# Two binarized 3x3 convolutions with batch norm: box sums of the second phase by three shifted products on TensorE

## The chip, the cores and the metric

The kernel runs on the eight cores of one Trainium2 chip. There is one launch, and the cores exchange nothing. The metric is the device time in microseconds of the slowest core, from one call of the program. Three runs of the kernel before took 438.64, 438.72 and 438.87 us; the median is 438.72 us.

## The reference

```python
def binary_block(x, w1, w2, ...):                # x: 32 x 256 x 28 x 28, w: 256 x 256 x 3 x 3
    a1  = alpha * (sign((x - beta)/alpha) + beta)
    out = batchnorm(conv3x3(a1, sign(w1 - mean) * alpha_w + mean), g1, b1) + x
    x1  = pos1 * relu(out) - neg1 * relu(-out)
    a2  = alpha * (sign((x1 - beta)/alpha) + beta)
    out = batchnorm(conv3x3(a2, binarize(w2)), g2, b2) + x1
    return pos2 * relu(out) - neg2 * relu(-out)
```

The padding is one pixel of zeros. A binarized weight is a sign times a factor of its output channel plus the mean of that channel. So each convolution is a product of signs, plus the channel's mean times the sum of all inputs in the 3x3 window. That second term, the same for all output channels but for a factor, is the box sum: the sum over 256 channels and over three rows and three columns around each pixel. Terms that depend on which taps fall on the padding are added with nine masks.

## The kernel before, in words

**Shares.** Each core computes the whole first convolution (all 256 channels, all 32 images), so that its batch norm needs no exchange, and 32 of the 256 output channels of the second. The 32 images are taken in eight quads of four. In a second-phase tile the 128 partitions are four images by 32 channels, and the 784 pixels are two halves of 14 rows (392 columns), one PSUM bank each.

**First phase** (to about 240 us). TensorE multiplies signs by packed weights; ScalarE and VectorE unpack; a matmul with a selection matrix sums the channels of a quad (`channel_sums`, line 470, the matmul is line 496); ScalarE copies that sum to `sums`; GpSimd adds three rows and three columns (`box_sums`, line 1272) into `box[:, g]`. Statistics follow.

**Second phase** (about 265 to 415 us). The three compute engines walk one list of 44 steps m, a step for each image and twelve behind, written out by hand on each engine (line 649 on TensorE, 1205 on VectorE, 1387 on GpSimd). Quad g starts at m = 6 + 4 g; its four steps are called 0 to 3. For an image, TensorE spreads the box sums and masks of the first convolution over the channels (`spread`, line 510) and, for three images in four, adds the input half by an fp32 identity product (`finish_input`, line 573); VectorE normalizes both halves (`normalize`, line 1068); GpSimd adds the input to the other half (`add_input`, line 1366); ScalarE takes signs twice for each half (lines 780 and 782); VectorE takes the larger of the two (`larger_sign`, line 1081) into `q`. In the fourth image VectorE adds the input half itself (`add_upper`, line 1076).

For a quad, TensorE makes channel sums of `q` at step 0. In this phase the three rows of the window are already summed by it: it multiplies three shifted views into the bank `term[:, 0]`, so only the three columns are left to add. VectorE copies the bank to `vert` at step 1 (`copy_channel_sums2`, line 1102). GpSimd adds column pairs into `hor` at step 2 (line 1288) and the third column into `box[:, g]` at step 3 (line 1291), each after its `add_input`. For the last quad VectorE makes both additions (`last_box_sums`, lines 1108 and 1109). TensorE multiplies `q` by the signs of the second weights in pieces (`products2`, line 602), into banks of which three are used in turn, and closes a quad with `spread2` (line 609) at step 1 of the next quad: for each half r a product of the masks (line 616) and one of the box sums (line 618), both with the weights `place2` and 64 contracted rows, partitions 0 to 63 for r = 0 and 64 to 127 for r = 1. VectorE copies the bank out at step 2 (`copy_z2`, line 1096) and takes its statistics at step 3 (`statistics2`, line 1119). The last quad is closed in two calls, one for each half, and its statistics are taken from the banks.

Then follow the second batch norm (a product of two columns with a small matrix, line 681), the last elementwise pass on all engines and the stores.

Semaphores that matter here: `chan_done` (TensorE, channel sums ready), `chan_copied` (copied to `vert` or `sums`), `box_ready` (box sums of a quad ready), `z2_done` (a quad closed by `spread2`), `first_done` (the first half of the last quad), `z2_copied`, `fin_term` and `fin_used` (bank of the first convolution's terms filled and used), `q2_ready` (signs of an image ready).

Of the kernel before, what the change touches and what calls it, by code (L numbers as in the profile page):

```python
# [16 lines left out]
IMAGES, CHANNELS, SIDE = 32, 256, 28  # L17
# [3 lines left out]
TAPS, KERNEL = 9, 3  # L21
FAN = CHANNELS * TAPS
ROWS = SIDE // 2
TILE = ROWS * SIDE
QUAD = 128 // OWN
QUADS = IMAGES // QUAD


PAD_ROWS, PAD_COLS, COL0 = SIDE + 2, SIDE + 2, 2
PLANE = PAD_ROWS * PAD_COLS  # L30
SLOT = HALVES * PLANE + 4
SUMS, BAND = (ROWS + 2) * PAD_COLS, ROWS * PAD_COLS
# [12 lines left out]
START = 6  # L45
# [36 lines left out]
def binary_resnet_block(nc, x, w1, w2, params, ident16, rows16, const32, out):  # L82
# [5 lines left out]
    with ctx:  # L88
# [15 lines left out]
        box = sb("box", [128, QUADS, TILE], fp16)  # L104
        place = sb("place", [128, QUAD, HALVES, 128], bf16)
        place2 = sb("place2", [128, 128], bf16)
        D2 = sb("D2", [128, 128], bf16)
        sums = sb("sums", [128, SUMS], fp16)
        vert = sb("vert", [128, BAND + 4], fp16)
        hor = sb("hor", [128, ROWS, SIDE], fp16)  # L110
# [81 lines left out]
        term = ctx.enter_context(nc.psum_tensor("term", [128, 2, 512], fp32))  # L192
# [14 lines left out]
        def band(flat, start):  # L207

            return flat[:, start:start + BAND].rearrange("p (r c) -> p r c", c=PAD_COLS)[:, :, 0:SIDE]

        def window(n, h, tap, r):
            return band(q[:, n % Q_SLOTS, :], h * PLANE + (ROWS * r + tap // KERNEL) * PAD_COLS + COL0 - 1 + tap % KERNEL)
# [16 lines left out]
        def z2_bank(g, r):  # L229

            k = 2 * g + r
            if k == 2 * QUADS - 1:
                return prod[:, 1, 0, :]
            return prod[:, 2, k % 3, :] if k % 3 < 2 else term[:, 1, :]
# [182 lines left out]
        def _(pe):  # L417
# [191 lines left out]
            def spread2(g, halves=(0, 1)):  # L609
                if g == 0:  # L610
                    pe.wait_ge(masks_loaded, 16)
                pe.wait_ge(box_ready, QUADS + g + 1)
                for r in halves:
                    part = slice(64 * r, 64 * r + 64)
                    flat = masks[part, :, :].rearrange("p r c -> p (r c)")
                    nc.tensor.matmul(z2_bank(g, r)[:, 0:TILE], place2[part, :], flat, start=False, stop=False,  # L616
                                     skip_group_check=True)
                    last = nc.tensor.matmul(z2_bank(g, r)[:, 0:TILE], place2[part, :], box[part, g, :], start=False,
                                            stop=True, skip_group_check=True)
                last.then_inc(z2_done if 1 in halves else first_done, 1)  # L620

            pe.wait_ge(c16_loaded, 16)
# [250 lines left out]
        def _(dve):  # L873
# [4 lines left out]
            def link(ins):  # L878

                steps[0] += 1  # L880
                ins.then_inc(small_step, 1)
                dve.wait_ge(small_step, steps[0])
# [215 lines left out]

            def copy_channel_sums2(g):
                dve.wait_ge(chan_done, QUADS + g + 1)  # L1100
                dve.wait_ge(box_ready, QUADS + g)
                copy(vert[:, 0:BAND], term[:, 0, 0:BAND]).then_inc(chan_copied, 1)  # L1102

            def last_box_sums():

                left = COL0 - 1
                dve.wait_ge(chan_copied, 2 * QUADS)
                link(tt(hor[:, :, :], band(vert, left), band(vert, left + 1), ALU.add))
                tt(box[:, QUADS - 1, :].rearrange(rc, c=SIDE), hor[:, :, :], band(vert, left + 2),
                   ALU.add).then_inc(box_ready, 1)  # L1110

            def statistics2(g):
                if g < QUADS - 1:
# [91 lines left out]
            for m in range(IMAGES + 3 * QUAD):  # L1205
                g, step = (m - START) // QUAD, (m - START) % QUAD
                if 0 <= m - 3 < IMAGES:
                    larger_sign(m - 3)
                if m < IMAGES:
                    normalize(m, 0)  # L1210
                if step == 0 and 0 <= g < QUADS:
                    own_branch(g)
                if step == 1 and 0 <= g < QUADS:
                    copy_channel_sums2(g)
                    if g == QUADS - 1:
                        last_box_sums()
                if step == 2 and 0 <= g - 1 < QUADS - 1:
                    copy_z2(g - 1)
                if m < IMAGES and upper_by_vector(m):
                    add_upper(m)  # L1220
                if step == 3 and 0 <= g - 1 < QUADS and m < IMAGES:
                    statistics2(g - 1)
                if m < IMAGES:
                    if upper_by_vector(m):
                        dve.wait_ge(upper_added, m // QUAD + 1)
                    normalize(m, 1)
                if step == 0 and 0 <= g < QUADS:
                    own_maxout(g)
                if step == 3 and 0 <= g - 1 < QUADS and m >= IMAGES:
                    statistics2(g - 1)  # L1230
# [16 lines left out]
        def _(pool):  # L1247
# [21 lines left out]
                    last = copy(D2[:, at:at + hi - lo], tappart[:, 0, :, :].rearrange("p a t -> p (a t)")[:, lo:hi])  # L1269
                last.then_inc(rows_ready, 1)  # L1270

            def box_sums(k, part=None):

                g, step, left = k % QUADS, 3 * k if k < QUADS else 2 * QUADS + k - 2, COL0 - 1
                if part in (None, 0):
                    pool.wait_ge(chan_copied, k + 1)
                if k >= QUADS and part == 0:

                    pool.wait_ge(fin_term, 2 * QUAD * (k - QUADS + 1))
                if k < QUADS:  # L1280
                    tt(vert[:, 0:BAND], sums[:, 0:BAND], sums[:, PAD_COLS:PAD_COLS + BAND], ALU.add).then_inc(pool_step, 1)  # L1281
                    pool.wait_ge(pool_step, step + 1)
                    tt(vert[:, 0:BAND], vert[:, 0:BAND], sums[:, 2 * PAD_COLS:2 * PAD_COLS + BAND],
                       ALU.add).then_inc(pool_step, 1)
                    pool.wait_ge(pool_step, step + 2)
                if part in (None, 1):

                    tt(hor[:, :, :], band(vert, left), band(vert, left + 1), ALU.add).then_inc(pool_step, 1)
                    pool.wait_ge(pool_step, step + 3)
                if part in (None, 2):  # L1290
                    tt(box[:, g, :].rearrange(rc, c=SIDE), hor[:, :, :], band(vert, left + 2),
                       ALU.add).then_inc(box_ready, 1)

                    pool.wait_ge(box_ready, k + 1)

            def edge_values():

# [64 lines left out]
            def add_input(m):  # L1362
                slot = m % V_SLOTS
                pool.wait_ge(half_loaded[0][m % X_SLOTS], 16 * (m // X_SLOTS + 1))
                pool.wait_ge(fin_used, 2 * m + 1)
                tt(late[:, slot, 0, :], late[:, slot, 0, :], xs[:, m % X_SLOTS, 0, :], ALU.add).then_inc(x_added, 1)  # L1366
# [17 lines left out]
            tt(edge_strip, edge_all[:, 0:2], edge_all[:, 2:4], ALU.add).then_inc(strips_ready, 1)  # L1384
            pool.wait_ge(group_done, GROUPS * IMAGES)
            nc.gpsimd.memset(D_flat, 0.0).then_inc(cleared, 1)
            for m in range(IMAGES + 3 * QUAD):
                g, step = (m - START) // QUAD, (m - START) % QUAD
                if m < IMAGES:
                    add_input(m)  # L1390
                if step and 0 <= g < QUADS - 1:
                    box_sums(QUADS + g, step - 1)
            pool.wait_ge(final_ready, 1)
            for g in LINE_BY_POOL:
                pool.wait_ge(normal_ready, ON_VECTOR.index(g) + 1)
# [81 lines left out]
```

## Time and profile before

| what | value |
|---|---|
| median of three runs | 438.72 us |
| profiled execution, slowest core | 438.6 us |
| its span, first to last instruction of core 3 | 436.8 us |
| spans of the eight cores | 433.6 to 436.8 us |
| VectorE busy | 394.5 us, 90% |
| TensorE busy (matmul) | 366.1 us, 84% |
| ScalarE busy | 349.4 us, 80% |
| GpSimd busy | 157.9 us, 36% |
| mean granted TensorE clock by core | 0.946 to 0.956 |

The profiled execution stands 1.8 us above its span (438.6 against 436.8) and 0.1 us below the median. Busy shares are averages over phases with different limits, so they do not say what bounds the second phase; for that one reads the busy time in stretches of it, and what ended the waits.

### The profile page before, as it was taken

The numbers are of one execution on the slowest core, as the hardware profiler recorded it, in microseconds if no ns is written. First come the engines' busy times: TensorE is split into PE (matmuls) and PEld (weight loads), VectorE is DVE, ScalarE is ACT, GpSimd is POOL, SyncE is SP. The second block draws the span as 40 slices with busy tenths as digits, with TensorE's granted clock in tenths as the row PEclk, the third lists the DMA queues.
The fourth block names the chain that finished last, engine by engine and source line by source line (L and its number), as shares of the span: only waits on it lengthen the run. The fifth ranks groups of instructions, "written<-read, shape, count | busy, mean of one in ns | idle before, by whom it ended". The sixth has DMA issues, their size and how long they took to land. (4 is left out here: it accounts for less than half of the span.)

```text
span 436.8 us, 8402 instructions; the slowest of 8 cores (433.6 to 436.8 us)
## 1 busy us (share of the span) xinstructions
PE 366.1 (84%) x3233; PEld 188.2 (43%) x3233; DVE 394.5 (90%) x620; ACT 349.4 (80%) x463; POOL 157.9 (36%) x184
## 2 busy tenths in 40 slices
PE   0189899899999999999999624879989989898963
PEld 0045445455555554545545312234444444444431
DVE  4579989999999999999999987599999999999686
ACT  1898988789899998989977435889889899899055
POOL 7005730440400304006052404437566475565022
PEclk9999989999999999999999965589999999999968
DMA  7978232424334233232070023767867768650006
GB/s 207 341 199 289 83 140 75 147 75 148 94 129 149 95 127 136 91 144 75 2 221 2 1 31 83 248 186 223 251 186 231 216 173 257 210 164 21 2 37 257
DMA packets 19293, 62.75 MB, mean 144 GB/s; under 512 B 3206, under 2 KB 4022, under 8 KB 19126
## 3 DMA queue, kind: packets, MB, share of 16 engines
q1 hardware_dynamic: 18678, 61.92, 44.6%
q8 instruction: 25, 0.41, 0.4%
q10 hardware_dynamic: 576, 0.30, 0.3%
q14 instruction: 14, 0.11, 0.1%
HBM read 55.79 MB, written 3.21 MB: 135 GB/s over the span
## 5 line engine op out<-in xcount | busy, mean ns | idle before, releaser
L558 PE MATMUL prod<-q,w1t 128*128 128x392 f16 (+3 forms) x1152 | 199.2, 330 | 0.7 <-ACT w1t L802 0.7
L558 PEld LDWEIGHTS prod<-q,w1t 128*128 128x128 f16 x1152 | 109.7, 98 | 83.5 <-issue 12.4
L1366 POOL TENSOR_TENSOR late<-late,xs 128x784 f32<-128x784 f32 x32 | 61.3, 1914 | 72.7 <-DVE late L1068 72.7
L780 ACT ACTIVATE q<-late,small 128x784 f16<-128x784 f32 x64 | 66.4, 1037 | 15.5 <-DVE q L1081 7.2
L1068 DVE SCALAR_TENSOR_TENSOR late<-conv,small,prod 128x784 f32<-128x784 int16 x64 | 64.9, 1020 | 8.2 <-PE prod L510 8.1
L743 ACT ACTIVATE late<-late 128x784 f32<-128x784 f32 x64 | 54.7, 855 | 18.2 <-DVE late L987 17.6
L987 DVE SCALAR_TENSOR_TENSOR late<-term,small,conv 128x784 f32<-128x784 f32 x60 | 61.7, 1028 | 6.4 <-PE term L510 6.4
L782 ACT ACTIVATE w1t<-late,small 128x784 f16<-128x784 f32 x64 | 65.9, 1029 | 0.0
L980 DVE TENSOR_TENSOR conv<-conv,late 128x1568 int16<-128x1568 int16 x64 | 65.0, 1015 | 0.1
L972 DVE SCALAR_TENSOR_TENSOR late<-late,prod 128x784 int16<-128x784 int16 x64 | 61.7, 964 | 2.9 <-ACT late L738 2.7
L738 ACT ACTIVATE late<-prod 128x784 int16<-128x784 f32 x64 | 52.5, 820 | 10.8 <-PE prod L558 10.6
L1281 POOL TENSOR_TENSOR vert<-sums 128x420 f16<-128x420 f16 x8 | 7.2, 906 | 144.4 <-ACT sums L762 144.4
L702 ACT ACTIVATE q<-xs,small 128x1568 f16<-128x1568 f32 x32 | 54.0, 1689 | 0.0
L573 PE MATMUL prod<-xs,c 128*128 128x392 f32 x96 | 44.2, 589 | 9.7 <-DVE late L1068 9.0
L602 PE MATMUL prod<-q,w2t 128*32 128x378 f16 (+3 forms) x792 | 37.7, 327 | 1.5 <-DVE conv L1096 1.5
L1081 DVE TENSOR_TENSOR q<-q,w1t 128x1568 f16<-128x1568 f16 x32 | 37.0, 1155 | 0.5 <-ACT w1t L782 0.5
L972 DVE SCALAR_TENSOR_TENSOR conv<-conv,prod 128x784 int16<-128x784 int16 x32 | 30.9, 966 | 0.3 <-ACT conv L738 0.3
L738 ACT ACTIVATE conv<-prod 128x784 int16<-128x784 f32 x32 | 26.1, 815 | 5.8 <-PE prod L558 5.3
L573 PEld LDWEIGHTS prod<-xs,c 128*128 128x128 f32 x96 | 18.7, 217 | 27.5 <-DVE late L1068 16.6
L510 PE MATMUL prod<-box,place 64*128 64x392 f16 x132 | 23.7, 369 | 7.8 <-DVE late L1068 4.0
L602 PEld LDWEIGHTS prod<-q,w2t 128*32 128x32 f16 x792 | 19.1, 96 | 14.7 <-issue 3.3
L510 PEld LDWEIGHTS prod<-box,place 64*128 64x128 bf16 x132 | 6.1, 95 | 35.4 <-issue 19.4
(222 smaller groups left out, 384.0 us busy)
## 6 DMA issues: line engine op xcount, KB each, us to landing
xs<-x SPq DMA_DIRECT2D x32, 784.0 KB, 4.4
xs<-x SPq DMA_DIRECT2D x64, 392.0 KB, 4.8
conv<-late SPq DMA_DIRECT2D x32, 98.0 KB, 4.3
out<-conv SPq DMA_DIRECT2D x8, 392.0 KB, 2.8
conv<-w SPq DMA_DIRECT2D x6, 384.0 KB, 9.0
conv<-w SPq DMA_DIRECT2D x1, 1152.0 KB, 18.6
c<-const ACTq DMA_DIRECT2D x1, 192.0 KB, 10.9
box<-rows SPq DMA_DIRECT2D x2, 85.8 KB
```

The costliest lines, as they stand in the source:

```text
L558: last = nc.tensor.matmul(prod[:, i, r, 0:TILE].rearrange(rc, c=SIDE)[:, part[0], part[1]], w1c[:, GROUP_CHUNKS * i + c, :], window(n, h, ...
L573: nc.tensor.matmul(prod[:, 1, r, 0:TILE], ident32, xs[:, m % X_SLOTS, 1, TILE * r:TILE * r + TILE], start=True, stop=False)
L602: last = nc.tensor.matmul(z2_bank(g, r)[OWN * j:OWN * j + OWN, 0:TILE].rearrange(rc, c=SIDE)[:, part[0], part[1]], w2t[:, h, tap, :], wind ...
L738: nc.scalar.activation(to.rearrange("p (r c) -> p r c", r=2), prod[:, i, :, 0:TILE], ACT.Copy, scale=1.0 / PACK).then_inc(upper_ready, 1)
L743: nc.scalar.activation(z[:, o, :], z[:, o, :], ACT.Square, accum_out=zsq[:, o, n:n + 1]).then_inc(squared, 1)
L780: nc.scalar.activation(inner(m)[:, o, :, :], late[:, slot, o, :].rearrange(rc, c=SIDE), ACT.Sign, bias=bias_sign[:, o:o + 1], scale=scale_ ...
L782: last = nc.scalar.activation(other_sign[:, m % 2, o * PIX:(o + 1) * PIX], late[:, slot, o, :], ACT.Sign, bias=bias_sign[:, o:o + 1], scal ...
L972: stt(to.rearrange("p (r c) -> p r c", r=2), up.rearrange("p (r c) -> p r c", r=2), -PACK, prod[:, i, :, 0:TILE], ALU.mult, ALU.add).then_ ...
L980: tt(whole, whole, hl[:, n % 2, i - 1, :, :].rearrange("p o f -> p (o f)"), ALU.add).then_inc(ready, 1)
L987: stt(z[:, o, :].rearrange("p (r c) -> p r c", r=2), stat_bank(n)[:, :, 0:TILE], boxval[:, o:o + 1], conv[:, n, o, :].rearrange("p (r c) - ...
L1068: stt(late[:, slot, o, :].rearrange("p (r c) -> p r c", r=2), conv[:, m, o, :].rearrange("p (r c) -> p r c", r=2), scale[:, o:o + 1], prod ...
L1366: tt(late[:, slot, 0, :], late[:, slot, 0, :], xs[:, m % X_SLOTS, 0, :], ALU.add).then_inc(x_added, 1)
```

## The change

In the second phase nobody adds the three columns ahead of `spread2`. The matmul of the box sums becomes three, each with a view of the channel sums shifted by one column (28 of each 30 elements), all into the same bank. `spread2` waits for the copy instead of the box sums. The copies of two quads in a row go to different buffers, `vert` for even quads and `sums` for odd ones; a copy waits until the `spread2` of two quads earlier is done. `last_box_sums` and GpSimd's part of the step list go. The first phase keeps its box sums on GpSimd.

```diff
+        def row_sums(g):
+            return sums if g % 2 else vert
 
             def spread2(g, halves=(0, 1)):
                 if g == 0:
                     pe.wait_ge(masks_loaded, 16)
-                pe.wait_ge(box_ready, QUADS + g + 1)
+                pe.wait_ge(chan_copied, QUADS + g + 1)
+                rows3 = row_sums(g)
                 for r in halves:
                     part = slice(64 * r, 64 * r + 64)
                     flat = masks[part, :, :].rearrange("p r c -> p (r c)")
                     nc.tensor.matmul(z2_bank(g, r)[:, 0:TILE], place2[part, :], flat, start=False, stop=False,
                                      skip_group_check=True)
-                    last = nc.tensor.matmul(z2_bank(g, r)[:, 0:TILE], place2[part, :], box[part, g, :], start=False,
-                                            stop=True, skip_group_check=True)
+                    for right in range(KERNEL):
+                        last = nc.tensor.matmul(z2_bank(g, r)[:, 0:TILE].rearrange(rc, c=SIDE), place2[part, :],
+                                                band(rows3[part, :], COL0 - 1 + right), start=False,
+                                                stop=right == KERNEL - 1, skip_group_check=True)
                 last.then_inc(z2_done if 1 in halves else first_done, 1)
...
             def copy_channel_sums2(g):
                 dve.wait_ge(chan_done, QUADS + g + 1)
-                dve.wait_ge(box_ready, QUADS + g)
-                copy(vert[:, 0:BAND], term[:, 0, 0:BAND]).then_inc(chan_copied, 1)
-
-            def last_box_sums():
-
-                left = COL0 - 1
-                dve.wait_ge(chan_copied, 2 * QUADS)
-                link(tt(hor[:, :, :], band(vert, left), band(vert, left + 1), ALU.add))
-                tt(box[:, QUADS - 1, :].rearrange(rc, c=SIDE), hor[:, :, :], band(vert, left + 2),
-                   ALU.add).then_inc(box_ready, 1)
+                if g < 2:
+                    dve.wait_ge(box_ready, QUADS)
+                else:
+                    dve.wait_ge(z2_done, g - 1)
+                copy(row_sums(g)[:, 0:BAND], term[:, 0, 0:BAND]).then_inc(chan_copied, 1)
...
                 if step == 1 and 0 <= g < QUADS:
                     copy_channel_sums2(g)
-                    if g == QUADS - 1:
-                        last_box_sums()
...
-            for m in range(IMAGES + 3 * QUAD):
-                g, step = (m - START) // QUAD, (m - START) % QUAD
-                if m < IMAGES:
-                    add_input(m)
-                if step and 0 <= g < QUADS - 1:
-                    box_sums(QUADS + g, step - 1)
+            for m in range(IMAGES):
+                add_input(m)
```

GpSimd's `box_sums` is cut to its first-phase form, with the same four additions in the same order.

## Rows read from the trace of the kernel before

**Rows 1.** Busy time in 17 us of the second phase: window, its length, PE, PEld, DVE, ACT, POOL busy (instructions), clock, DMA
```profile
349.00:366.00 17.00, 15.79 (x225) 7.41 (x224) 17.00 (x21) 15.15 (x17) 10.05 (x6) 1.00 0.73 216
```

**Rows 2.** The chain that ended last, in order of time: start us, us, what
```profile
400.42 0.96 DVE conv L1096 x2
...
414.10 0.58 DVE zst L1119
```

**Rows 3.** VectorE in order of time, second phase: start us, us, instruction
```profile
328.84 0.58 DVE L1102 CAST vert<-term 128x420 f16<-128x420 f32 x1
...
334.51 1.06 DVE L1081 TENSOR_TENSOR q<-q,w1t 128x1568 f16<-128x1568 f16 x1
...
339.20 1.00 DVE L1081 TENSOR_TENSOR q<-q,w1t 128x1568 f16<-128x1568 f16 x1
...
344.17 0.97 DVE L1081 TENSOR_TENSOR q<-q,w1t 128x1568 f16<-128x1568 f16 x1
...
346.50 1.02 DVE L1068 SCALAR_TENSOR_TENSOR late<-conv,small,prod 128x784 f32<-128x784 int16 x1
...
385.98 1.08 DVE L1081 TENSOR_TENSOR q<-q,w1t 128x1568 f16<-128x1568 f16 x1
...
397.48 0.58 DVE L1102 CAST vert<-term 128x420 f16<-128x420 f32 x1
```

**Rows 4.** GpSimd in order of time, one quad; in brackets the idle time before and what ended it
```profile
332.87 1.87 POOL L1366 TENSOR_TENSOR late<-late,xs 128x784 f32<-128x784 f32 x1 [1.94 <-DVE late L1068]
334.69 1.58 POOL L1288 TENSOR_TENSOR hor<-vert 128x392 f16<-128x392 f16 x1
336.69 1.85 POOL L1366 TENSOR_TENSOR late<-late,xs 128x784 f32<-128x784 f32 x1 [0.41 <-DVE late L1068]
338.50 0.86 POOL L1291 TENSOR_TENSOR box<-hor,vert 128x392 f16<-128x392 f16 x1
```

**Rows 5.** TensorE in order of time, the same quad and the start of the next
```profile
339.38 1.55 PE L573 MATMUL prod<-xs,c 128*128 128x392 f32 x4 [1.11 <-DVE late L1068]
...
343.11 0.33 PE L616 MATMUL prod<-masks,place 64*128 64x392 f16 x1
343.11 0.33 PE L616 MATMUL term<-masks,place 64*128 64x392 f16 x1
343.28 0.33 PE L618 MATMUL prod<-box,place 64*128 64x392 f16 x1
...
343.54 1.58 PE L573 MATMUL prod<-xs,c 128*128 128x392 f32 x4
345.05 0.34 PE L510 MATMUL prod<-box,place 64*128 64x392 f16 x2
```

**Rows 6.** TensorE in order of time, the end of the second phase
```profile
401.42 3.12 PE L602 MATMUL prod<-q,w2t 128*32 128x392 f16 x72 [1.51 <-DVE conv L1096]
404.37 2.30 PE L496 MATMUL term<-q,sel 128*32 128x420 f16 x48
406.61 0.34 PE L616 MATMUL prod<-masks,place 64*128 64x392 f16 x2
...
407.04 3.11 PE L602 MATMUL term<-q,w2t 128*32 128x392 f16 x72
...
411.09 0.34 PE L616 MATMUL term<-masks,place 64*128 64x392 f16 x1
...
411.52 2.11 PE L602 MATMUL prod<-q,w2t 128*32 128x378 f16 x48
```

**Rows 7.** VectorE in order of time, the end of the second phase
```profile
401.29 1.60 DVE L1081 TENSOR_TENSOR q<-q,w1t 128x1568 f16<-128x1568 f16 x1
...
404.39 0.98 DVE L1081 TENSOR_TENSOR q<-q,w1t 128x1568 f16<-128x1568 f16 x1 [0.55 <-ACT w1t L782]
...
407.93 0.38 DVE L1109 TENSOR_TENSOR box<-hor,vert 128x392 f16<-128x392 f16 x1
```

**Rows 8.** GpSimd, its last instruction of the second phase
```profile
401.19 0.87 POOL L1291 TENSOR_TENSOR box<-hor,vert 128x392 f16<-128x392 f16 x1
```

More of the change, by code:

```diff
@@ L1270, in rows2, with box_sums @@
                 last.then_inc(rows_ready, 1)
[L1272 to L1294, printed above, removed]
+            def box_sums(g):
+                left = COL0 - 1
+                pool.wait_ge(chan_copied, g + 1)
+                tt(vert[:, 0:BAND], sums[:, 0:BAND], sums[:, PAD_COLS:PAD_COLS + BAND], ALU.add).then_inc(pool_step, 1)
+                pool.wait_ge(pool_step, 3 * g + 1)
+                tt(vert[:, 0:BAND], vert[:, 0:BAND], sums[:, 2 * PAD_COLS:2 * PAD_COLS + BAND],
+                   ALU.add).then_inc(pool_step, 1)
+                pool.wait_ge(pool_step, 3 * g + 2)
+                tt(hor[:, :, :], band(vert, left), band(vert, left + 1), ALU.add).then_inc(pool_step, 1)
+                pool.wait_ge(pool_step, 3 * g + 3)
+                tt(box[:, g, :].rearrange(rc, c=SIDE), hor[:, :, :], band(vert, left + 2), ALU.add).then_inc(box_ready, 1)
+                pool.wait_ge(box_ready, g + 1)
             def edge_values():
```

## The prediction

> **What bounds the kernel now.** I read the busy time by windows first, to see what each stretch of the second phase is limited by. In the 17 us from 349 VectorE is busy for all 17.00, TensorE for 15.79, ScalarE for 15.15 and GpSimd for 10.05 [rows 1]. So in the steady part the rate is VectorE's. Its copies of the channel sums give the length of a quad: the third one starts at 328.84 and the seventh at 397.48 [rows 3], four quads in 68.64 us, 17.16 us each. Work added to TensorE costs nothing there as long as it stays ahead of VectorE; work taken from GpSimd brings something only where GpSimd had held VectorE back.
>
> Then I read the chain that ended last. From 400.42 (two VectorE copies out of banks) it goes to TensorE, and it leaves TensorE at 414.10, with the last statistics on VectorE [rows 2]. TensorE's own list shows the change of regime: before the products that start at 401.42 it had waited 1.51 us for VectorE's copy, and behind them piece follows piece without a wait [rows 6]. These 12.7 us (401.42 to 414.10) are TensorE's alone, so each column added to it there lengthens the kernel. The prediction rests on three questions: what an added product costs, how many lie in this tail, and what VectorE gets back before it.
>
> **One added product.** The change replaces one product of line 618 by three of the same 392 columns, same weights, same bank, 64 contracted rows: two more for each half. The product of line 618 starts 0.17 us behind that of line 616, though each lasts 0.33: their flow overlaps [rows 5]. What is new is that the moving view skips 2 of 30 elements. The nearest row for such a view is line 602's first piece of the tail: 72 products with such windows, four side by side in the array, so 18 passes, in 404.37 - 401.42 = 2.95 us, 0.164 us each [rows 6]. So a view with gaps runs no slower than a plain one. The lower bound is 0.164 us and the upper one is a product that doesn't overlap its neighbour, 0.33 us. I take 0.17, since the row of line 618 is the same product in the same bank.
>
> **How many on the path.** Both halves of a quad are closed in one call but for the last quad. Their products lie side by side: those of line 616 for the two halves start together at 343.11, that of line 618 at 343.28, and the next work at 343.54, 0.43 us behind the first [rows 5]. A call for one half only takes as long: 411.09 to 411.52 is 0.43 us [rows 6]. Two halves cost one. So each call of `spread2` grows by 2 x 0.17 = 0.34 us, whether it closes one half or two. Three calls lie in the tail: at 406.61 (quad 6), at 411.09 (first half of quad 7), and the one that ends at 414.10. That makes 3 x 0.34 = +1.02 us; by the bounds +0.98 to +1.98.
>
> **The other calls.** Quads 0 to 5 are closed while VectorE is the limit. After the call at 343.11 TensorE makes the input product at 343.54 and the spread at 345.05, ready at 345.39, and VectorE starts the normalization that needs it only at 346.50 [rows 3, 5]: 1.11 us of cover for 0.34 us, 0.77 left. What is late next is TensorE's following input product, and that lateness ends in the 1.11 us for which TensorE waits for VectorE before line 573 once in a quad, as before 339.38 [rows 5]. I cost these six calls at nothing; without the cover they would cost 6 x 0.34 = 2.0 us.
>
> **What GpSimd gives back.** GpSimd leaves out seven pairs of additions, in a quad 1.58 and 0.86 us of its time [rows 4]. None of it delayed its own next task: between the first addition and the next `add_input` it idles 0.41 us, for VectorE [rows 4]. What it can give is time of VectorE's line 1081, which reads two SBUF tensors. Alone it takes 0.97 us [rows 3]. In the tail it runs beside the last GpSimd addition: that one lasts from 401.19 to 402.06, line 1081 starts at 401.29 and takes 1.60 [rows 7, 8]. Of 0.77 us of overlap 0.62 to 0.63 came back as delay: VectorE stands still until about 0.15 us before GpSimd's recorded end. Read by this measure, the steady quad says: line 1081 at 334.51 takes 1.06; the GpSimd instruction that ran when it began is `add_input`, recorded to 334.74, which stays; 0.23 - 0.15 = 0.08 us of the 0.09 are its. The first addition at 334.69 came second and costs VectorE nothing. The second addition, 338.50 to 339.36, meets line 1081 at 339.20, which takes 1.00 in place of 0.97: 0.03 us [rows 3, 4]. The pattern stands in five quads (line 1081 takes 1.06 at 334.51, 1.08 at 385.98 in the last of them), and in the first one the second addition costs about as much. So some 6 x 0.03 = 0.2 us come back ahead of the tail. The 0.63 us in the tail itself come back to VectorE, but not to the end: TensorE needs those signs only with the channel sums at 404.37 [rows 6, 7].
>
> The Trainium skill (SBUF — State Buffer, "SBUF: two separate sides") says that VectorE with two SBUF inputs and GpSimd exclude each other over a shared pair of ports, that the first to start holds it for its whole instruction, and that the other blocks. The trace agrees on who waits. By the whole overlap instead of the overlap less 0.15 us, each second addition would cost 0.16 us and the gain would be 1.0 us instead of 0.2.
>
> **The rest of the edit.** `spread2` now waits for the copy: for quad 2 that ended at 329.42 and the call runs at 343.11; for the last quad the copy replaces box sums that were ready at 408.31 for a call at 411.09 [rows 3, 5 to 7]. It costs nothing: the wait was over, and is over sooner. The copy of a quad waits for the closing of two quads earlier, which stands four steps before it in the list, nearly a quad's 17.16 us; so nothing queues behind it on VectorE. `last_box_sums` takes two additions of 0.38 us [rows 7] from VectorE where it is ahead of TensorE: nothing. No DMA is added, removed or moved, so SP's queue is as before, and GpSimd's has only `add_input` left.
>
> **The sum.** Against the profiled execution, 438.6 us: + 1.02 - 0.2 = 439.4. That execution stands 0.1 us below the median of 438.72; against the median the forecast is 439.5 us, +0.19%. A measurement of this kernel can tell about 0.2% (0.88 us) from no change, so the forecast is just inside "no change".
>
> **Rivals.**
> (1) The halves no longer lie side by side. Today only one product stands in the queue between line 616's of one half and that of the other; after the change three do. If the second half starts only when the first half's last product does, the call at 406.61 takes seven places instead of the two it takes now: 5 x 0.17 = 0.85 in place of 0.34, so +0.51 more, and 440.0 us, slower. The steady calls would take 0.85 us of the 1.11 us of cover and still be hidden. It decides from the second half's start: more than 0.3 us behind the first half's. For it speaks that no row shows such a deep queue; against it, that the second half passed one product without any delay. The Trainium skill (TensorE: Matmul & The Clock Gate, "Part 3: Packing small matmuls — row/col tiling") says that only weight loads are pulled ahead while matmuls start and end in program order. By that the two products of line 616 could not start together, as they do in this trace; taken as it stands it gives this rival. Chance 0.22.
> (2) The cover of the steady quads doesn't hold, as VectorE needs its banks sooner than I read or TensorE's lateness sums up: up to 2.0 us more, 441.5 us. Against it are 0.77 us left and a wait that ends the lateness each quad. Chance 0.05.
> (3) GpSimd's silence is worth more: the 0.09 us of line 1081 in five quads are its first addition's after all, and each second one weighs 0.16: 5 x 0.09 + 6 x 0.16 = 1.4 us in place of 0.2, and 438.3 us. For it speaks that both additions do overlap line 1081; against it the measure above. Chance 0.13. With the half of it, 438.9.
> (4) The tail is not TensorE's in the way the chain says, and the added products fill gaps between pieces: then nothing is added, 438.5 us; with (3) too, 437.3, faster. No row shows such gaps. Chance 0.05.
> The forecast keeps 0.55.
>
> **How the numbers follow.** The forecast's own spread is about 0.3 us each way (0.164 or 0.17 per product, what GpSimd gives back, the noise of medians), 439.2 to 439.9, and a third of it lies above 439.6, the bound of slower. So slower: 0.18 + 0.22 x 0.9 + 0.05 = 0.43. Faster, below 437.84, needs (4) with (3): 0.03. The rest is the same, 0.54. The range runs from 438.8, which takes in most of (3), to 440.2, which takes in (1); the upper bound of an added product (+1.98 in the tail, 440.5) stays out.
>
> **What would show it.** In the profile after: line 618's matmuls three times as many, starts 0.17 us apart; both halves' first matmul at one time (if not, rival 1); each of the three calls of the tail 0.77 us from its first start to the next work; quads 17.13 us long on VectorE (17.4 and more: rival 2; 17.0: rival 3); line 1081 at 1.06 to 1.08 us in the place where it follows `add_input`, and at 0.97 where it took 1.00. The prediction is wrong if the time from TensorE's last wait to the end of its products grows by something other than 1.0 us, or if a quad changes by over 0.1 us.

## The result and the profile after

The changed kernel takes 440.06 us (median of 8 runs, 439.30 to 441.98) against 438.77 us for the kernel before (8 runs), 1.3 us between the two medians; the ratio over all runs is 1.0038, with a 95% interval of 1.0019 to 1.0056. That ratio makes the change 1.7 us slower, with 0.8 to 2.5 us as its bounds: above the forecast of 439.5 and, but for the very edge of the interval, on the far side of the 0.2% that separates "no change" from "slower". The profiled execution took 440.51 us, with a longest span of 437.5 us, on core 0.

Busy time in two windows of it. The first answers to the one of before [rows 1], with the same columns; the second lies in the tail.

```profile
349.00:366.00 17.00, 16.17 (x229) 7.64 (x228) 17.00 (x21) 15.18 (x17) 7.72 (x4) 1.00 0.70 214
400.00:415.00 15.00, 13.73 (x283) 7.73 (x280) 8.72 (x16) 4.02 (x5) 0.00 (x0) 1.00 0.04 9
```

In the steady part VectorE is busy for all 17.00 us as before. TensorE went from 15.79 to 16.17 us and GpSimd from 10.05 to 7.72. So the added products found room there. The end of the phase does not have that room. This is its chain of waits (start us, us, what):

```profile
400.09 0.96 DVE conv L1103 x2
401.05 0.04 issue
401.09 3.12 PE prod L606 x62
404.22 2.13 PE term L500 x41
406.35 0.28 PE prod L621 x2
406.63 0.52 PE prod L624 x6
407.15 3.04 PE term L606 x70
410.19 1.00 PE prod L606 x21
411.19 0.27 PE term L621
411.46 0.52 PE term L624 x3
411.98 2.04 PE prod L606 x45
414.02 0.27 PE prod L621
414.29 0.54 PE prod L624 x3
414.83 0.02 issue
414.85 0.58 DVE zst L1121
```

From TensorE's last wait to VectorE's last statistics it is 414.85 - 401.09 = 13.76 us; it was 12.68 (401.42 to 414.10 [rows 2, 6]): +1.08 us. Line 624 is the shifted product. It takes 0.52 to 0.54 us in each of the three calls, whether six products stand there (two halves) or three (one half).

TensorE in order of time at the closing of quad 2 (a wait would stand in brackets; there is none):

```profile
343.04 0.33 PE L621 MATMUL prod<-masks,place 64*128 64x392 f16 x1
343.05 0.34 PE L621 MATMUL term<-masks,place 64*128 64x392 f16 x1
343.20 0.34 PE L624 MATMUL prod<-vert,place 64*128 64x392 f16 x1
343.22 0.34 PE L624 MATMUL term<-vert,place 64*128 64x392 f16 x1
...
343.83 1.58 PE L577 MATMUL prod<-xs,c 128*128 128x392 f32 x4
345.35 0.34 PE L514 MATMUL prod<-box,place 64*128 64x392 f16 x2
```

The halves start 0.01 us apart (together before [rows 5]), and the call takes 343.83 - 343.04 = 0.79 us in place of 0.43. VectorE meanwhile:

```profile
328.79 0.58 DVE L1112 CAST vert<-term 128x420 f16<-128x420 f32 x1
...
334.47 1.03 DVE L1088 TENSOR_TENSOR q<-q,w1t 128x1568 f16<-128x1568 f16 x1
...
339.12 0.96 DVE L1088 TENSOR_TENSOR q<-q,w1t 128x1568 f16<-128x1568 f16 x1
...
346.38 1.01 DVE L1075 SCALAR_TENSOR_TENSOR late<-conv,small,prod 128x784 f32<-128x784 int16 x1
```

The larger sign (line 1088) takes 1.03 and 0.96 us where it took 1.06 and 1.00 [rows 3]: 0.07 us a quad. Four quads take 68.37 us (third to seventh copy), 17.09 us each in place of 17.16.

**Two marks.** Spans of cores differ by some us, mostly ahead of the second phase: in the execution after, the first of the two instructions named below starts 290.8 to 295.4 us into the span, by the core, and from the second one to the end it is 21.9 to 22.4 us. So I compare the stretch between two instructions of VectorE: its first copy of channel sums and the aggregate behind the last statistics. On core 0 after:

```profile
295.40 0.58 DVE L1112 CAST vert<-term 128x420 f16<-128x420 f32 x1
...
415.46 0.59 DVE L1127 BATCH_NORM_AGGREGATE small<-zst 128x2 f32<-128x96 f32 x1
```

That is 120.06 us. Over the eight cores it is 120.06 to 120.13 after, 119.36 to 119.49 before: means 120.10 and 119.41, so +0.69 us, and no core is an exception. The measure tells 0.1 us. It accounts for half of the 1.3 us between the medians. The other half is outside the spans: the time less the longest span was 1.8 us in the profiled execution before and is 440.51 - 437.5 = 3.0 us in the one after. I call this the rest.

### The profile page after: what moved, and what is told of

It reads as the page before. It is cut to its first block and busy times, and to the rows that moved or that the text cites. A ratio compares the mean times of both kernels' runs of the same rounds, so it can differ in the third digit from the quotient of the medians.

```text
span 437.5 us, 8443 instructions; the slowest of 8 cores (432.9 to 437.5 us)
## 1 busy us (share of the span) xinstructions
PE 368.6 (84%) x3265; PEld 190.2 (43%) x3265; DVE 396.2 (91%) x618; ACT 348.8 (80%) x463; POOL 141.2 (32%) x170
## 5 line engine op out<-in xcount | busy, mean ns | idle before, releaser
L1088 DVE TENSOR_TENSOR q<-q,w1t 128x1568 f16<-128x1568 f16 x32 | 35.9, 1122 | 1.2 <-ACT w1t L789 1.2
L514 PEld LDWEIGHTS prod<-box,place 64*128 64x128 bf16 x132 | 6.1, 95 | 35.4 <-issue 22.4
```

## The experiments

All kernels ran in five rounds beside the kernel before. The table has what each left: the stretch between the marks (mean of eight cores of the profiled execution), the length of a quad (third to seventh copy, by four), the mean rest over its runs, the length of TensorE's compiled list of instructions, and the ratio with its interval. The kernel before had four sets of runs beside them, 103 in all, with a rest of 1.75 to 1.87 us in every run.

| kernel | marks us | quad us | rest us | list | ratio |
|---|---|---|---|---|---|
| before | 119.41 | 17.16 | 1.80 | 3273 | 1 |
| after | 120.10 | 17.09 | 2.52 | 3305 | 1.0038 (1.0019 to 1.0056) |
| e1 the same again | 120.09 | 17.09 | 2.39 | 3305 | 1.0032 (1.0019 to 1.0045) |
| e2 quads 6, 7 boxed | 119.01 | 17.09 | 1.81 | 3297 | 0.9998 (0.9986 to 1.0009) |
| e3 only 6, 7 shifted | 120.48 | 17.16 | 1.88 | 3281 | 1.0023 (1.0013 to 1.0034) |
| e4 additions kept | 120.54 | 17.18 | 2.16 | 3305 | 1.0043 (1.0031 to 1.0055) |
| e5 halves in turn | 120.11 | 17.10 | 1.93 | 3305 | 1.0039 (1.0027 to 1.0051) |
| e6 before, 36 waits | 119.42 | 17.17 | 2.08 | 3309 | 1.0010 (0.9998 to 1.0022) |
| e7 masks in box | 118.53 | 17.10 | 2.45 | 3293 | 0.9991 (0.9981 to 1.0002) |
| e8 nine products | 126.65 | 18.44 | 1.80 | 3369 | 1.0181 (1.0166 to 1.0195) |
| e9 after, 36 waits | 120.09 | 17.10 | 1.85 | 3341 | 1.0015 (1.0005 to 1.0025) |
| e10 after, GpSimd waits | 120.51 | 17.15 | 2.56 | 3305 | 1.0048 (1.0033 to 1.0064) |
| e11 nine in turn | 120.53 | 17.39 | 1.85 | 3369 | 1.0024 (1.0013 to 1.0035) |
| e12 e7, 36 waits | 118.52 | 17.10 | 1.98 | 3329 | 0.9975 (0.9965 to 0.9984) |
| e13 before, 72 waits | 119.41 | 17.16 | 2.03 | 3345 | 1.0011 (1.0001 to 1.0022) |
| e14 after, 63 waits | 120.09 | 17.10 | 1.81 | 3368 | 1.0014 (1.0005 to 1.0022) |
| e15 after, 9 waits | 120.08 | 17.10 | 2.36 | 3314 | 1.0020 (1.0010 to 1.0030) |
| e16 e7, 72 waits | 118.51 | 17.10 | 1.89 | 3365 | 0.9981 (0.9973 to 0.9990) |

**e1: is it the traces' 0.7 us or the timed 1.3?** No edit.

> The changed kernel again, unchanged. Theory A (the traces' account: the tail of TensorE 1.08 us longer, VectorE's part before it 0.33 us shorter, nothing else): 0.75 us slower than the kernel before, ratio about 1.0017, and the 1.3 us between the first medians hold 0.5 us of scatter. Theory B (the change costs some 0.6 us more in a place that the chain doesn't show, such as the start of the cores against one another): again 1.3 to 1.7 us, ratio 1.003 to 1.004. Rival 3 with more silence of GpSimd: under 0.3 us.

It came out 0.32% slower (+1.4 us), the marks again at 120.09, the rest at 2.39 us (1.87 to 3.51 in twelve runs). So theory B stood in its size, and the gap is no scatter of one set: the work costs 0.7 us, and 0.6 us more lies in the rest.

**e2 and e3: which calls cost.** The set of quads closed by shifted products is a constant; the others are closed by box sums as before.

```diff
-                    for right in range(KERNEL):
+                    for right in range(KERNEL if g in SHIFTED else 0):
+        SHIFTED = (0, 1, 2, 3, 4, 5)      # e2; (6, 7) in e3
```

> Quads 0 to 5 closed by three shifted products, quads 6 and 7 by box sums as before (GpSimd's for 6, VectorE's for 7). Theory A: the three calls in the tail are back to two places each (the last wait of TensorE to its last product 12.7 us, not 13.8), and GpSimd's gift of 0.3 us in the steady quads stays: 0.3 us faster than the kernel before, ratio 0.9993; 1.0 us faster than the changed kernel. Theory B: what it costs elsewhere stays, so at least 0.3 us slower than the kernel before. If the steady calls did cost time, it is slower than before by that.

> The reverse: quads 0 to 5 by GpSimd's box sums, only quads 6 and 7 by shifted products. Theory A: the tail costs its whole 1.08 us, GpSimd's additions stay in the steady quads: 17.16 us a quad, 1.0 to 1.1 us slower than the kernel before, ratio 1.0024, and 0.3 us slower than the changed one. Theory B: about as slow, as the cost elsewhere isn't there: under 1.1 us.

Between the marks e2 takes 0.40 us less than before and e3 1.07 us more; the sum, +0.67, is the change's +0.69. So the six steady calls cost nothing and their quads give 0.4 us, and the two last quads cost the whole 1.08 us. In e3 the tail's calls look like those of the change (start us, us, instruction):

```profile
410.86 0.34 PE L630 MATMUL term<-masks,place 64*128 64x392 f16 x1
411.04 0.68 PE L636 MATMUL term<-sums,place 64*128 64x392 f16 x3
411.65 2.11 PE L612 MATMUL prod<-q,w2t 128*32 128x378 f16 x48
```

0.79 us for a half. The timed ratio of e3 agrees with its marks (+1.0 us, rest 1.88). That of e2 (-0.1 us, interval -0.6 to +0.4) can't tell nothing from the 0.4 us; its marks can.

**e4: what GpSimd's additions take from VectorE.**

```diff
+                if step and 0 <= g < QUADS - 1:
+                    unused_sums(g, step - 1)      # hor and box as before; nobody reads them
```

> The changed kernel, with GpSimd's two additions of a quad still made and their result unused. Theory A: a quad takes 17.15 us again in place of 17.09 and TensorE's tail is 13.8 us: 1.0 to 1.1 us slower than the kernel before, 0.3 us slower than the changed one. Line 1088 (the larger sign) takes 1.00 to 1.01 us in the place where it meets the second addition, and stays at 1.06 to 1.08 where it follows the input's addition; if that 1.06 to 1.08 were the first addition's doing, it is 0.97 without the additions and 1.07 here.

The quad is back at 17.18 us and the stretch 0.44 us longer than in the change. VectorE's two places in e4:

```profile
334.76 1.07 DVE L1088 TENSOR_TENSOR q<-q,w1t 128x1568 f16<-128x1568 f16 x1
...
339.46 1.01 DVE L1088 TENSOR_TENSOR q<-q,w1t 128x1568 f16<-128x1568 f16 x1
```

1.07 and 1.01 us, against 1.03 and 0.96 without the additions. Rounding blurs steps of this size, so here are the means of forty places (five quads on eight cores) for the larger sign, line 1081 before and 1088 in the others. In the second place it takes 1.007 us before, 0.960 after and 1.010 in e4: the second addition costs it 0.05 us. In the first place it takes 1.073 us before, 1.045 after and 1.074 in e4: 0.03 us come and go with the first addition, and the other 0.085 us above 0.960 belong to `add_input`, which stays. The expectation had offered only "all" or "nothing" for the 1.06 to 1.08; it is a part. Whether that part is the addition's own doing e4 can't say, since GpSimd's waits for it came back with it; e10 can.

**e5: does the order of the halves matter?**

```diff
-                for r in halves:
...
-                    for right in range(KERNEL):
+                for turn in range(KERNEL + 1):      # 0: the masks, then the three shifted products
+                    for r in halves:
```

> The changed kernel with the eight products of a closing in another order: masks of both halves, then each shifted product of both halves in turn. If the two halves already run side by side, whatever the order (what the trace of the changed kernel shows: 0.80 us for two halves, 0.79 for one), nothing moves: the call of quad 6 takes 0.79 to 0.80 us, the tail 13.8 us, the time 0.7 us (traces) to 1.4 us (timed) above the kernel before. If the order had cost something (rival 1), the call gets shorter. The time outside the spans, 1.8 us in the kernel before and 2.4 us on average in the changed one, stays at 2.4 if it belongs to the change's work, and may move if it hangs on something accidental.

120.11 us between the marks: with four products for each half the order is worth nothing. Rival 1 doesn't hold at this length. The rest is 1.93 us on average in five runs (1.76 to 2.04), lower than in the changed kernel, though the products and the length of the list are the same. Yet the timed ratio is 1.0039, as high as the change's. The longest spans of these runs stand 1.3 us above those of the kernel before in the same set, where the marks hold 0.7 us. So the part of a span that lies outside the marks scatters by some tenths from kernel to kernel too, and why it is longer here is not known.

**e6: the rest, from the other side.** The kernel before, with nothing but waits that are long over added in `spread2`. The eight turns in each of nine calls make 36 instructions of the compiled list; the profile has 8438 in place of 8402.

```diff
                 pe.wait_ge(box_ready, QUADS + g + 1)
+                for _ in range(8):
+                    pe.wait_ge(box_ready, QUADS + g + 1)
```

> The kernel before with 36 more instructions in TensorE's list, all of them waits that were over long ago, four in each closing. Theory B1 (what the timed runs of the change cost beyond their traces comes from TensorE's longer list of instructions): the time outside the spans rises from 1.8 us to 2.2 or more, and the time is 0.4 us or more above the kernel before. Otherwise both stay: within 0.2 us of the kernel before, and 1.8 us outside the spans.

The work is the same to 0.01 us between the marks, and yet the rest is 2.08 us on average: seven of twelve runs above the 1.87 us that the kernel before never passed, the longest 2.89. So the rest can grow with no work added at all. It falls short of the 2.2 us that theory B1 asked for, and the time, +0.4 us, reaches the bound that I had set with an interval that still holds zero.

**e7: fewer products in the tail.** As e2, and in quads 6 and 7 the last addition writes only the twelve rows of box sums in each 32, so the mask rows loaded for the first convolution stay in the same buffer, and the product of the masks is not needed.

```diff
-                tt(box[:, QUADS - 1, :]..., hor[:, :, :], band(rows3, left + 2), ALU.add).then_inc(box_ready, 1)
+                for at in range(0, 128, 32):
+                    own = slice(at, at + MASK_ROW)
+                    last = tt(box[own, QUADS - 1, :]..., hor[own, :, :], band(rows3[own, :], left + 2), ALU.add)
+                last.then_inc(box_ready, 1)
...
+                    if g in SHIFTED:
                         nc.tensor.matmul(... masks ...)
```

> Quads 0 to 5 by shifted products; quads 6 and 7 by box sums that are written only into the rows of box sums, so that the mask rows which lie in the same buffer stay, and one product closes a half instead of two. Theory A: each of the three calls of the tail takes 0.26 us in place of 0.43, so the tail is 0.5 us shorter than before (12.2 us from TensorE's last wait), and with the 0.4 us from the steady quads it is 0.9 us faster than the kernel before, ratio 0.9980. If VectorE's four short additions of the last quad come too late for the call, TensorE waits for them there: at most 0.5 us lost.

TensorE's tail:

```profile
400.98 3.15 PE L612 MATMUL prod<-q,w2t 128*32 128x392 f16 x72 [1.09 <-DVE conv L1116]
403.95 2.31 PE L506 MATMUL term<-q,sel 128*32 128x420 f16 x48
406.19 0.34 PE L634 MATMUL prod<-box,place 64*128 64x392 f16 x2
406.46 3.11 PE L612 MATMUL term<-q,w2t 128*32 128x392 f16 x72
...
410.50 0.34 PE L634 MATMUL term<-box,place 64*128 64x392 f16 x1
410.77 2.11 PE L612 MATMUL prod<-q,w2t 128*32 128x378 f16 x48
```

The calls take 0.27 us, VectorE's four short additions are no obstacle, and the stretch is 118.53 us, 0.88 less than before: the expected 0.9. But the timed ratio is 0.9991, since the rest stood at 2.45 us. The work and the rest move apart here too.

**e8: how deep is the cover?**

```diff
-                    for right in range(KERNEL if g in SHIFTED else 0):
+                    for right in [0, 1, 2] * (3 if g in SHIFTED else 0):
```

> As the kernel with only quads 6 and 7 by box sums, but with nine shifted products for each half in quads 0 to 5 (each of the three made three times, so their sums count threefold in those quads). That is 8 more than before, 8 x 0.17 = 1.36 us a call, against the 1.11 us of cover that the prediction read. Theory A: what is over shows on VectorE, some 0.25 us a quad, quads of 17.3 to 17.4 us in place of 17.09 and 1.5 to 2 us more in the time than with three. If the cover is deeper than read, a quad stays at 17.1 us. If it was thinner than read, a quad takes 17.6 us or more.

The box sums of quads 0 to 5 count three times here, so this kernel and e11 don't compute the reference; they are for timing only. A quad takes 18.44 us, much more than expected. The closing of quad 2 on TensorE shows why:

```profile
344.97 0.33 PE L630 MATMUL prod<-masks,place 64*128 64x392 f16 x1
345.14 1.20 PE L636 MATMUL prod<-vert,place 64*128 64x392 f16 x6
346.01 0.34 PE L630 MATMUL term<-masks,place 64*128 64x392 f16 x1
...
346.53 1.38 PE L636 MATMUL term<-vert,place 64*128 64x392 f16 x7
347.84 1.58 PE L583 MATMUL prod<-xs,c 128*128 128x392 f32 x4
```

The second half starts at 346.01, 1.04 us behind the first, when only three products of the first half are left to start. So TensorE let a matmul of the other 64 rows pass three waiting ones here, and not more; in the closings of the other quads, too, the lag is 1.03 to 1.04 us. The call takes 2.87 us, 2.44 more than before, and VectorE waits in front of the normalization that needs the spread behind it:

```profile
349.74 1.03 DVE L1087 SCALAR_TENSOR_TENSOR late<-conv,small,prod 128x784 f32<-128x784 int16 x1 [1.34 <-PE prod L520]
```

2.44 - 1.11 = 1.33 us was to be expected from the cover that the prediction read; it is 1.34. The cover was read right, and rival 1's mechanism exists, from the fourth waiting product on.

**e9: the change with idle waits.**

```diff
                 rows3 = row_sums(g)
+                for _ in range(8):
+                    pe.wait_ge(chan_copied, QUADS + g + 1)
```

> The changed kernel with 36 waits more in TensorE's list, all of them over long ago. The work is the same, so from VectorE's first copy of channel sums to its aggregate a core takes 120.1 us as in the changed kernel (119.4 before). Theory B2 (the time outside the spans, 1.8 us in the kernel before and 2.4 on average in the changed one, depends on how the program lies, not on the work): it may come out anywhere from 1.8 to 2.5 us here. Theory B3 (it comes from the work of the change): 2.4 us again. The time is 0.7 to 1.5 us above the kernel before.

With the same work (120.09 us) the rest is 1.85 us (1.74 to 1.95 in eleven runs), and the ratio 1.0015: +0.66 us, what the marks say. So the change's own work doesn't bring the longer rest with it (B3 falls). Nor is it the chip's doing: e10 and e15 ran on the same one as e9 and had 2.56 and 2.36 us.

**e10: the same on GpSimd.**

```diff
                 add_input(m)
+                for _ in range(2 if m % 3 else 1):
+                    pool.wait_ge(fin_used, 2 * m + 1)
```

> The changed kernel with 21 waits more in GpSimd's list, over at once, so that this list is as long as in the kernel before. Work as in the changed kernel, 120.1 us between the two marks. B2: the time outside the spans may fall back to 1.8 us, and then the time is 0.7 to 0.9 us above the kernel before. B3: 2.4 us outside, 1.4 us above.

The rest stayed at 2.56 us (1.82 to 3.50 in six runs). And the waits were not free: 120.51 us between the marks, 17.15 a quad. The traces show where that comes from, and it answers what e4 left open. The first place of line 1088 in the changed kernel and here, with the `add_input` that was running when it began:

```profile
332.81 1.87 POOL L1355 TENSOR_TENSOR late<-late,xs 128x784 f32<-128x784 f32 x1 [1.92 <-DVE late L1075]
334.47 1.03 DVE L1088 TENSOR_TENSOR q<-q,w1t 128x1568 f16<-128x1568 f16 x1
```

```profile
330.33 1.87 POOL L1355 TENSOR_TENSOR late<-late,xs 128x784 f32<-128x784 f32 x1 [1.94 <-DVE late L1075]
331.97 1.06 DVE L1088 TENSOR_TENSOR q<-q,w1t 128x1568 f16<-128x1568 f16 x1
...
336.66 0.96 DVE L1088 TENSOR_TENSOR q<-q,w1t 128x1568 f16<-128x1568 f16 x1
```

Line 1088 takes 1.06 us in the first place with no addition there at all. Over the forty places it is 1.072 us, as in the kernel before (1.073) and in e4 (1.074). In these three kernels waits stand in GpSimd's list ahead of that `add_input`, and it starts 0.17 us behind the VectorE instruction that releases it; in the changed kernel it is 0.14 us. So it overlaps line 1088 by 0.24 us in place of 0.21, and line 1088 is longer by that difference. The first addition itself costs VectorE nothing.

**e11: nine products, in turn.** e8 with the loops exchanged, as in e5.

> Nine shifted products a half in quads 0 to 5 as in the run before with nine, but the two halves in turn, product by product. There a closing took 2.87 us, since the second half started 1.04 us behind the first (TensorE let it pass three waiting products, not more). If that reading is right, in turn it takes 10 x 0.17 + 0.1 = 1.8 us, 1.37 us more than before the change, 0.26 us above the 1.11 us of cover, and a quad takes 17.3 to 17.4 us in place of 18.4. If the order doesn't matter, 18.4 us again.

TensorE, the first and the last of the pairs:

```profile
342.39 0.33 PE L631 MATMUL prod<-masks,place 64*128 64x392 f16 x1
342.39 0.33 PE L631 MATMUL term<-masks,place 64*128 64x392 f16 x1
...
343.94 0.34 PE L634 MATMUL prod<-vert,place 64*128 64x392 f16 x1
343.95 0.34 PE L634 MATMUL term<-vert,place 64*128 64x392 f16 x1
344.21 1.58 PE L583 MATMUL prod<-xs,c 128*128 128x392 f32 x4
```

The call takes 1.82 us in place of 2.87, a quad 17.39 us in place of 18.44, and the stretch between the marks 120.53 us in place of 126.65, with the same products. The reading of e8 holds.

**e12 to e16: the best version, and what the rest follows.** e12 is e7 with e9's waits. e13 is e6 with 16 turns in place of 8, e14 and e15 are e9 with 14 and 2, e16 is e12 with 16.

> The kernel with the masks kept in the box buffer of quads 6 and 7 (118.5 us between the two marks, 0.9 us less than before, but 2.45 us outside the spans), with 36 waits more in TensorE's list. B2: the time outside the spans may come back to 1.8 us, and then the kernel is 0.9 us faster than before, ratio 0.998. B3: 2.4 us outside again, ratio 0.9991.

> The kernel before with 72 idle waits more on TensorE (3345 instructions in its list; 3273 before, 3305 in the changed kernel, 3341 where the excess was gone). Theory B4 (the excess outside the spans follows the length of TensorE's list and is there only between about 3290 and 3330): 1.8 us outside the spans, the time within 0.2 us of the kernel before. If longer lists cost on their own, more than 0.4 us above. If the excess is scatter of the program's placement without an order, anything from 1.8 to 2.5 us.

> The changed kernel with 63 idle waits more on TensorE (3368 instructions). B4: 1.8 us outside the spans and 0.6 to 0.8 us above the kernel before, as with 36 waits more. B3 (it belongs to the change's work): 2.4 us and 1.4 us above.

> The changed kernel with 9 idle waits more on TensorE (3314 instructions). B4: this length lies in the band, so the excess stays, 2.1 us or more on average outside the spans with single runs above 2.5, and 1.0 to 1.5 us above the kernel before. If it is 1.8 us here, the length is not what it follows.

> The fastest version (masks kept in the box buffer of quads 6 and 7, shifted products before) with 72 idle waits more on TensorE (3365 instructions). B4: 1.8 us outside the spans, 118.5 us between the two marks, so 0.9 us faster than the kernel before, ratio 0.9980, as with 36 waits more (0.9975).

e12 is faster than both kernels: ratio 0.9975, 1.1 us, with 118.52 us between the marks. e16 repeats it at 0.9981. e14 has the change at 1.0014 with a rest of 1.81 us, and e15, in the band, has a rest of 2.36. That is as B4 said. But e13, the kernel before with the longest padding, has 2.03 us, four of eleven runs above 1.87 and one at 3.0, where B4 wanted 1.8; and e2 stands in the band (3297) with 1.81. And e5 has the changed kernel's length with 1.93. So the length of TensorE's list is not what the rest follows by itself, and B4 falls as a rule. What is shown is that idle waits alone move the rest, upward in one program and downward in another. Which feature of a program it follows, and where in the time it lies, stays open, since no instruction of any core is in it.

## Why the prediction was wrong

**What bounds the kernel: right.** VectorE in the steady quads, TensorE alone in the tail. e2 and e3 separate the two as the prediction had.

**One added product, and how many on the path: right in mechanism, a little small.** 0.34 us a call and 1.02 in all were forecast; the calls grew by 0.36 to 0.37 and the tail by 1.08.

**The other calls at nothing: right.** e2 has all six and takes less than before. The cover of 1.11 us was measured in e8 by going past it.

**What GpSimd gives back: too small.** 0.4 us in place of 0.2 (e2: 0.40; e4: 0.44). Two terms of it were mis-sized. The second addition's cost was put at 0.03 us; it is 0.05 (1.007 to 0.960 on average). And the prediction took the part of line 1081's 1.06 us that belongs to `add_input` as a thing "which stays". 0.03 us of it went, because `add_input` starts that much sooner where GpSimd has no waits ahead of it (e10). That the first addition costs VectorE nothing was right. The measure behind it, overlap less 0.15 us, holds with 0.13: overlaps of 0.64, 0.24, 0.21 and 0.175 us made the larger sign longer by 0.51, 0.11, 0.085 and 0.05 us. The Trainium skill (SBUF — State Buffer, "SBUF: two separate sides") has the first to start hold the ports for its whole instruction. By the recorded ends of GpSimd's instructions it is the overlap less 0.13 us in this case, so the rule's gain of 1.0 us did not come.

**Rival 1: false here, true further on.** With three waiting products the halves start 0.01 us apart. The Trainium skill (TensorE: Matmul & The Clock Gate, "Part 3: Packing small matmuls — row/col tiling") has matmuls start and end in program order; the traces show a matmul on the other rows start ahead of up to three that were issued before it, and e8 and e11 show that the order counts from there on. Rivals 2 and 4 are refuted by e2 and the chain. Rival 3 was right in its sign, with 0.2 us of its 1.2, and not in its reason for the first addition. Two of its numbers don't fit the rest of the prediction: its terms make a quad of 16.9 us, not the 17.0 given as its sign, and its full 438.3 us lies below the range's lower bound of 438.8, which takes in only the half of it.

**The step that failed: the sum.** The work's own balance was forecast at +0.8 us and is +0.69, as a tail 0.06 us longer than forecast and a gift 0.2 us larger partly cancel; that it comes so near is in part luck. It was set "against the profiled execution, 438.6 us", which tacitly took the 1.8 us between span and time as a constant of the kernel. It is not. It was the same to 0.1 us in every run of the kernel before, but it is 2.4 to 2.5 us on average in the changed kernel, and these 0.6 to 0.7 us carry the result from the edge of "no change" to 1.3 to 1.7 us. e9 and e14 show the change without them: 1.0015 and 1.0014, +0.6 to +0.7 us, inside the 0.2%. e5 warns against a split to the tenth: it is as slow as the change with a rest of 1.93 us. What makes the rest longer stays open; that it is not the work is what e6, e9 and e14 show. A prediction could not have had its size from one trace; it could have had the term, with a wider range upward, as the range held the median by only 0.14 us.

## What to carry to other kernels

Cost an added matmul by where it stands: six closings beside a busy VectorE were free, three behind TensorE's last wait cost their full columns, and the best version takes the cheap half of the change and does the opposite in the tail. Compare two kernels between two marks inside the program, on every core, before the times: that told 0.1 us where the medians of one and the same kernel differed by 0.6 us between sets (438.16 to 438.78). Where a result of a few tenths of a per cent hangs on the time outside the spans, time the same kernel with some idle waits added; if the time moves and the stretch between the marks doesn't, it was not the edit's work. Look at the marks too, as waits can be work: on GpSimd they cost 0.4 us (e10).

## What was not expected of the hardware

- The time outside all spans was 1.75 to 1.87 us in 103 runs of one program and 1.78 to 3.88 us in 20 runs of another that does 0.7 us more work. Idle waits added to TensorE's list raised it in the first program (2.08 us on average) and lowered it in the second (1.85 us).
- TensorE started a 64-row matmul of the other 64 rows ahead of three waiting ones, not of more: the halves 0.01 us apart with three, 1.04 us apart with nine (six places late).
- A moving view that skips 2 of 30 columns ran at 0.17 to 0.18 us for 392 columns, like a plain one.
- GpSimd waits that are over at once, put between its instructions, made the next instruction start 0.03 us later behind its releaser (0.17 in place of 0.14 us), and lengthened a quad by 0.05 us (e10).
- A VectorE instruction on two SBUF tensors that met a running GpSimd addition was longer by their overlap less 0.13 us, for overlaps from 0.175 to 0.67 us.
